# A new order of SyncE's transfers, and the edge rows first in each token shift, in a pipelined local attention kernel

**Profiler page.** The page is one execution under the profiler, slowest core; times in us unless marked ns, Lnnn a source line. Parts: engine busy times, 40 slices in busy tenths (PEclk is TensorE's granted clock), DMA queues, the critical chain, the costliest instruction groups (busy, mean ns, idle before and its releaser), DMA issues.

```text
span 3375.0 us, 76018 instructions
## 1 busy us (share of the span) xinstructions
PE 3133.4 (93%) x25688; PEld 2188.5 (65%) x25752; DVE 2340.2 (69%) x4232; ACT 2285.3 (68%) x6196; POOL 1785.7 (53%) x2282
## 2 busy tenths in 40 slices
PE   7999999999999999999999689999999888888886
PEld 4666656656666666666666467777777666666675
DVE  5777767767777777777777567777777676566573
ACT  5666666666666666666666368777777676666674
POOL 2444444434434443444344577777777565566563
PEclk9999999999999999999999899999999999899998
DMA  4000000000000000000000111111111111111111
GB/s 115 5 11 10 1 11 11 4 9 10 11 3 11 11 11 1 11 11 4 4 8 10 44 35 37 35 34 36 35 41 27 42 44 28 44 46 29 42 44 40
DMA packets 95338, 81.54 MB, mean 24 GB/s; under 512 B 47538, under 2 KB 84412, under 8 KB 92988
## 3 DMA queue, kind: packets, MB, share of 16 engines
q1 hardware_dynamic: 95036, 77.80, 9.2%
HBM read 19.08 MB, written 8.39 MB: 8 GB/s over the span
## 4 chain that ended last, share of the span: by engine, by line
PE 69%; DVE 10%; DMA 7%; SPq 6%; issue 5%; POOL 1%; ACT 1%; DVEq 0%; POOLq 0%; ACTq 0%
PE bank L322 15%; PE bank L340 14%; PE bank L313 13%; PE bank L1001 8%; PE bank L262 8%; DMA late<-x_mid 6%; PE bank L350 3%; SPq L101 3%; PE bank L1093 2%; DVE rot_sin L1407 2%; DVE rot L1403 2%; PE bank L1037 1%; PE bank L1045 1%; DVE sumsq L1417 1%; SPq L91 1%
## 5 line engine op out<-in xcount | busy, mean ns | idle before, releaser
L658 POOL TENSOR_SCALAR probs<-probs,rec 128x512 f32<-128x512 f32 x1024 | 696.4, 694 | 971.1 <-DVE rec L449 952.7
L598 ACT ACTIVATE probs<-bank,negmax 128x512 f32<-128x512 f32 x1024 | 692.3, 684 | 320.6 <-DVE negmax L444 299.8
L444 DVE TENSOR_REDUCE negmax<-bank 128x2 f32<-128x1024 f32 x512 | 622.9, 1217 | 368.1 <-PE bank L313 368.1
L322 PEld LDWEIGHTS bank<-ident,probs 128*128 128x128 f32 x4096 | 453.3, 141 | 226.3 <-issue 168.4
L322 PE MATMUL bank<-ident,probs 128*128 128x128 f32 x4096 | 574.4, 278 | 12.0 <-issue 9.4
L340 PE MATMUL bank<-probsT,v 128*64 128x512 f32 x2048 | 497.7, 607 | 0.9 <-DVE late L474 0.9
L313 PE MATMUL bank<-kT,qT 64*128 64x512 f32 x3072 | 464.5, 419 | 1.8 <-DVE kT L439 1.4
L592 ACT ACTIVATE probsT<-bank 128x512 f32<-128x512 f32 x512 | 305.9, 597 | 225.9 <-PE bank L322 225.9
L313 PEld LDWEIGHTS bank<-kT,qT 64*128 64x128 f32 x3072 | 268.0, 186 | 228.6 <-issue 124.4
L1562 POOL TENSOR_TENSOR rot<-rot,rot_sin 128x1024 f32<-128x1024 f32 x128 | 303.8, 2374 | 175.8 <-DVE rot_sin L1407 172.1
L453 DVE COPY probsT<-bank 128x512 f32<-128x512 f32 x512 | 351.2, 686 | 39.2 <-PE bank L322 24.7
(11 more groups left out here) (120 smaller groups left out, 5285.0 us busy)
## 6 DMA issues: line engine op xcount, KB each, us to landing
v_mix<-v SPq DMA_DIRECT2D x32, 512.0 KB, 4.6
v_mix<-v SPq DMA_DIRECT2D x32, 384.0 KB, 6.0
x_slot<-in_L_attn_x SPq DMA_DIRECT2D x16, 256.0 KB, 2.9
work<-in_L_attn_x SPq DMA_DIRECT2D x8, 512.0 KB, 7.3
work<-late SPq DMA_DIRECT2D x16, 256.0 KB, 2.4
resid<-late SPq DMA_DIRECT2D x16, 256.0 KB, 2.1
x_slot<-work SPq DMA_DIRECT2D x32, 128.0 KB
late<-x_mid SPq DMA_DIRECT2D x32, 128.0 KB
```

What stands on the lines that cost most here:

```text
L322: last = nc.tensor.transpose(bank[:, 4 + h, k * P:(k + 1) * P], probs[:, t, h, k * P:(k + 1) * P], ident[:, :])
L444: nc.vector.tensor_reduce(negmax[:, t, :], bank[:, 2 * (t % 2):2 * (t % 2) + 2, :], AX_X, ALU.max, negate=True).then_inc(max_ready, 1)
L598: last = nc.scalar.activation(probs[:, t, h, :], bank[:, 2 * (t % 2) + h, :], ACT.Exp, bias=negmax[:, t, h:h + 1], accum_out=sums[:, t, h: ...
L658: nc.gpsimd.tensor_scalar(probs[:, t, h, :], probs[:, t, h, :], rec[:, t, h:h + 1], 1.0, ALU.mult, ALU.mult).then_inc(normed, 1)
```

**Timings so far.**

- time, median of 3: 3375.34 us (3372.43 to 3377.64)
- profiled execution, its own time / span: 3376.83 / 3375.0 us
- busy share of the span: PE, DVE, ACT, POOL: 93%, 69%, 68%, 53%
- chain that ended last: PE, DVE, DMA, SPq: 69%, 10%, 7%, 6%
- a stretch in layer 1, 2301 to 2341 us: PE busy 39.05 of 40 us, granted clock 1.00
- a stretch in layer 2, 2719 to 2767 us: PE busy 41.62 of 48 us, granted clock 0.93
- first transfer of `shift_mid` issued in layer 1: at 2301.27 and 2341.43 us, one step apart
- the same, whole of layer 2's steady part: 15 times from 2589.11 to 3271.44 us
- PE waiting for `v_mix`, 2740 to 3260 us: 52.1 us in 10 waits
- DVE waiting for the second shift, 2260 to 2620 us: 15.8 us in 9 waits
- DVE waiting for the second shift, 2740 to 3260 us: 100.6 us in 11 waits

**Computes.**

```python
def shift_token(t):
    t1, t2 = jnp.split(t, 2, axis=-1)
    t2 = jnp.pad(t2, ((0, 0), (1, 0), (0, 0)))[:, :-1]
    return jnp.concatenate([t1, t2], axis=-1)

def _layer(x, wqkv, qs, ksc, wo, lg, lb, w1, b1, w2, b2):
    h = shift_token(x)                       # first shift of a layer
    q, k, v = heads(h @ wqkv)                # 8 heads of 64
    q, k = rotary_xpos(l2norm(q) * qs, l2norm(k) * ksc)
    x = x + local_attention(q, k, v) @ wo    # windows of 64, own and previous
    h = shift_token(x)                       # second shift
    h = layernorm(h) * lg + lb
    a, g = jnp.split(h @ w1 + b1, 2, axis=-1)
    return x + (a * gelu(g)) @ w2 + b2

for l in range(2):
    x = _layer(x, ...)
x = layernorm(x0 + x)                        # x0: input of the local layers
```

**Modification.** SyncE's five calls of a step stand in another order, three of them with another item: `mix_v` stands first as before, with an item one later; `load_x` comes next and no longer behind `load_resid`; `store_out`, `load_resid` and `shift_mid` follow, `shift_mid` one item later. The sequence of issues of `load_resid` and `load_x` is thereby turned round, and `shift_mid` stands last. Two waits ahead of the first step (for the last normalised sequence and the stored residuals of the global part) are gone from SyncE; VectorE has them ahead of its first `add_mid`. In both shift functions the small transfer of the edge rows is issued first.

```diff
 def shift_halves(sp, to, source, done):
 
+    sp.dma_start(to[0:1, 1, 1:TILES, :], source[P - 1:P, 1, 0:TILES - 1, :]).then_inc(done, 16)
+    sp.dma_start(to[1:P, 1, :, :], source[0:P - 1, 1, :, :]).then_inc(done, 16)
     sp.dma_start(to[:, 0, :, :], source[:, 0, :, :]).then_inc(done, 16)
-    sp.dma_start(to[1:P, 1, :, :], source[0:P - 1, 1, :, :]).then_inc(done, 16)
-    sp.dma_start(to[0:1, 1, 1:TILES, :], source[P - 1:P, 1, 0:TILES - 1, :]).then_inc(done, 16)
 
 
 def shift_tokens(sp, to, source, done):
 
     half = P // 2
+    sp.dma_start(to[0:1, 1:TILES, half:P], source[P - 1:P, 0:TILES - 1, half:P]).then_inc(done, 16)
+    sp.dma_start(to[1:P, :, half:P], source[0:P - 1, :, half:P]).then_inc(done, 16)
     sp.dma_start(to[:, :, 0:half], source[:, :, 0:half]).then_inc(done, 16)
-    sp.dma_start(to[1:P, :, half:P], source[0:P - 1, :, half:P]).then_inc(done, 16)
-    sp.dma_start(to[0:1, 1:TILES, half:P], source[P - 1:P, 0:TILES - 1, half:P]).then_inc(done, 16)
...
         def step(s, l):
-            mix_v(at(s, 3))
-            store_out(at(s, 7), layer_at(s, 7, l))
-            shift_mid(at(s, 4))
+            mix_v(at(s, 2))
+            load_x(at(s, 0))
+            store_out(at(s, 6), layer_at(s, 6, l))
             load_resid(at(s, 3), layer_at(s, 3, l))
-            load_x(at(s, 0))
+            shift_mid(at(s, 3))
 
         wait_apart(sp, y_taken, STEPS, passed_sp)
         load_small()
         load_attention()
-        wait_apart(sp, ln_done, 16 * NB, passed_sp)
-        wait_apart(sp, base_stored, 16 * NB, passed_sp)
         step(0, 0)
-        for s in range(1, 8):
+        for s in range(1, 7):
             step(s, 0)
-        with sp.Fori(8, NB) as s:
+        with sp.Fori(7, NB) as s:
             step(s, 0)
...
```

More of the change, by code:

```diff
@@ L981, in _ @@
         load_attention()
-        wait_apart(sp, ln_done, 16 * NB, passed_sp)
-        wait_apart(sp, base_stored, 16 * NB, passed_sp)
         step(0, 0)
-        for s in range(1, 8):
+        for s in range(1, 7):
             step(s, 0)
-        with sp.Fori(8, NB) as s:
+        with sp.Fori(7, NB) as s:
             step(s, 0)
-        for s in range(NB, NB + 8):
+        for s in range(NB, NB + 7):
             step(s, 1)
-        with sp.Fori(NB + 8, LSTEPS) as s:
+        with sp.Fori(NB + 7, LSTEPS) as s:
             step(s, 1)
-        for s in range(LSTEPS, LSTEPS + 7):
+        for s in range(LSTEPS, LSTEPS + 6):
             step(s, 1)
```

**Forecast.** SyncE's issue order was taken to bound layer 2, TensorE nearly filling layer 1's steps. Savings of 108 us in layer 2, 6 in layer 1 and 4 at start and end, 118 off 3375.3, gave 3257 us; range 3238 to 3290.

**After the run.** New time over old: 0.9664, so faster.

The changed kernel takes 3261.38 us (3260.22 to 3262.42) against 3374.65 us before (each the median of 4 runs): ratio 0.9664, 95% interval 0.9647 to 0.968. Its profiled execution has a span of 3259.7 us, 115.3 less than before.

| part of the span | before, us | after, us | difference |
|---|---|---|---|
| up to the first second shift of layer 1 | 1980.0 | 1976.9 | -3.1 |
| 15 steps of layer 1 | 609.1 | 613.8 | +4.7 |
| 14 steps of layer 2 | 682.3 | 564.5 | -117.8 |
| from there to the end | 103.6 | 104.5 | +0.9 |

The account below looks back on a forecast made before the run.

Parts of the forecast that it names:

- What bounded the kernel: Layer 2: SyncE's order; the first shift waits behind the residual load, V and second shift behind it; steps of 48.7 us.
- The size in layer 2: Layer 2: second shift starts 5.0 us earlier, lands 2.4 us faster; 14 steps to about 41 us, 108 us saved.
- The wait for V: Layer 2: the wait of 5.2 us for v_mix goes in the same time as the 7.4 us and isn't added.
- The edge rows: Layer 1: edge rows first save 0.4 us in 15 steps, 6 us; nothing if all three transfers share one latency.
- Start and end: Start and end of the pipeline: 4 us saved.
- The way to the other side: First shift and V, issued later, cost each of 32 steps 3 us; layer 2 keeps its wait: 3400 us; slower 0.03.

**Why the prediction was right, and which of its terms were off.**

**What bounded the kernel.** The prediction said that in layer 2 SyncE's order of issue set the step: the first token shift stood behind the residual load's wait for GpSimd, and V and the second shift stood behind the first shift. That is the main cause of the outcome, and it is shown. Exchanging only these two calls in the kernel before, the first shift ahead of the residual load, gave 3262.8 us, as fast as the full change with its 3261.4, from 3375 us. Moving only the first shift back behind the residual load in the changed kernel gave 3338.2 us, so 77 of the 113 us were lost again, with V still early.

**How near the sum came.** The sum gave 3257 us and 3261.4 was measured, but part of that nearness is luck. In the traces the gain in layer 2 was 9.8 us larger than forecast, the edge rows, forecast to save 6 us in layer 1, went with a loss of 4.7 there, and start and end gave 1.8 less: errors of some 10 us either way that cancelled.

**The size in layer 2.** It forecast 108 us from 14 steps that fall from 48.7 to 41 us; the traces show 117.8, with a step of 40.3. The term was sized on a step without an output store: there x_mid, the second shift's data, waited 5.0 us for its shift and the shift took 2.4 us longer to land than in layer 1. For the later steps with their store it said only "more". There the store's issue (1.76 us) stood in front of the second shift too: in one of them x_mid was done at 3073.00 us (VectorE's line below) and its shift was issued at 3080.95 (SyncE's lines), 8.0 us later.

```profile
3072.32 0.68 DVE L1459 TENSOR_TENSOR x_mid<-bank,work 128x512 f32<-128x512 f32 x1
```

```profile
3078.92 1.76 SPq L958 DMA_DIRECT2D out<-out_slot  x1
3080.95 1.92 SPq L91 DMA_DIRECT2D late<-x_mid  x1
```

After the change the delay is 0.17 us.

**The wait for V.** It said that TensorE's 5.2 us a step for V ran in the same time and must not be added. That holds: all of a step's loss was 8.4 us (48.7 less 40.3), where the second shift's 7.4 and V's 5.2 would add up to 12.6. Each of the two alone costs most of that loss: 5.4 us with only the second shift late, and 7.4 us with only V late, which came later there than in the kernel before. But V is no side matter, as the prediction left it, and what was expected of a kernel with V issued behind the second shift, a loss of no more than some 3 us a step, was wrong: with V issued last and the second shift in time the kernel took 3482.0 us, slower than before the change (3375). TensorE has little to spare: 39 of 40 us busy, so a wait of 6.25 us in its own order can't be made up.

**The edge rows.** It forecast 6 us saved by issuing the small transfer of the edge rows first (the rows that pass from one tile's last partition to the next tile's first). The sign was wrong. With the new order but the edge rows last the kernel took 3256.6 us, 4.8 us less than the full change; in the kernel before, the edge rows first cost 0.26% (interval 0.17 to 0.35; 3384.8 us). The step that failed is the assumption behind this term, that the small transfer, issued third, ended the shift, so that issuing it first could bring the landing forward. The 7.33 us from the third issue to the landing were not its own latency. What ends it is the transfer of 127 rows, which both orders issue second: it moves at 25 GB/s for about 5 us, while 128 rows pass in a burst of up to 350 GB/s. Cut into 112 and 15 rows it let the shift land 4.3 us after its first issue instead of 8.85, VectorE no longer waited for it, and the kernel took 3238.4 us, 23 less than the full change. The Trainium skill has the rule, in "DMA: Bandwidth & Descriptors", Why a DMA increments its semaphore by 16 and not by 1: the number of DMA engines that share a transfer is the largest one up to 16 that divides the slowest dimension of its access patterns, with 127 partitions named as a case of one engine. By that rule, the trace agrees: 127 rows crawl, 128 and 112 rows don't. Why the edge rows first are slightly worse than last (8.85 against 8.68 us to the landing) was not taken apart.

**Start and end.** It gave 4 us for them. The traces show 2.2, of which 2.8 arose before the changed part, so little or nothing is left to the two waits taken away at the start; the kernel with the two calls exchanged kept them and was as fast.

**The way to the other side.** The fear was that the first shift and V, issued later in layer 1's step, would get in the second shift's way. The first shift's three issues now start at 2322.89 us instead of 2319.34 in layer 1 and end about 8 us before the second shift's first at 2340.84. They don't meet, and the loss of 3 us in each step did not come.

**What to carry to other kernels.**

One engine that issues transfers in program order is a queue with one head: a transfer that waits for a late producer holds all behind it, so order the issues of a step by the time at which their data and room are ready, and look in the timeline for transfers issued back to back right after a long wait. Price every transfer by how soon its consumer must have it, since two late ones can overlap so that each alone looks harmless or fully to blame. Before reordering the parts of a copy, look at the rate while it runs: here a steady low rate at the end showed that one part's shape, not its place, ended it.

**What the runs showed of the hardware.**

- A transfer of 127 rows of 1 KB runs at 25 GB/s for about 5 us and one of 128 rows in a burst of up to 350 GB/s. In the first token shift the 508 pieces of 256 bytes run at 18 GB/s for some 7 us.
- The long issue belongs to the third transfer in the first shift, not to its size: it was the 0.8 KB one before (6.65 us in the step shown) and is the 128 KB one after (6.89 us). In the steady steps of all traces it takes 6.3 to 7.7 us, the most in the new order with the edge rows last. In both kernels it follows the one of 127 rows. That it waits for that one to drain was only argued; no run cut it in the first shift.
- V lands 5.8 us after its last issue when nothing slow was issued ahead of it and 8.8 us when issued right behind the second shift. Which part of the shift holds it back was not tested.
- TensorE's clock, before: 1.00 until 2732 us, 0.60 and 0.54 in the two stretches of 4 us after it, around and after the wait of 4.36 us for V, and 1.00 again from 2740 us.
